# Two wide graph layers: own rows summed in the same PSUM area as the edges, the bias as the last slot of every tile

### What does this kernel compute?

```
def _gcn_conv(x, src, dst, norm, w, b, n):
    h = x @ w
    msg = norm[:, None] * h[src]
    return segment_sum(msg, dst, num_segments=n) + b
# norm = dinv[src] * w_edge * dinv[dst], with a self loop of weight 2 at every node
x = x + gcn(relu(layernorm(x)))          # 4 x _gcn_conv, relu between
x = x + relation_layer(relu(layernorm(x)))
```

### Which lines change?

The wide layers no longer have a separate area for the own rows. The five transposes write `p_sum` itself (now two buffers of two banks), and the sums are added on top; the doubling moves into the relu (`scale=2.0`), which ACT now takes straight from PSUM in two pieces, one per bank, and the edge weights are halved once in setup (`W0_`). The bias becomes an edge: lane 127 of every tile is kept free (`LIVE` = 127 slots per tile), its index is row N of the table, where the bias is stored once, and its one-hot row is the block's half roots, which SP loads straight into partition 127 of the one-hot buffer. The one-hots of spans 0 and 2 now share one area of 625 columns by column of the block, and the middle one has its own 475, whose lane 127 stays zero. The order of nodes in the one-hots is by column (c, p), built from `nodes_cp`; a sum is therefore six matmuls, three spans by two banks. `SPAN` 0 grows from 360 to 365 nodes. `twice`, the DVE addition, the two bias matmuls and the bf16 cuts of roots and biases are gone. `p_z` has two buffers.

```diff
-SPAN = ((0, 360), (150, BN), (365, BN))
+SPAN = ((0, 365), (150, BN), (365, BN))
+LIVE = P - 1
...
+                        for tab, vec in ((t1_tab, b1), (t2_tab, b2), (yn_tab, b3)):
+                            sp.dma_start(tab[N:N + 1, :], vec.rearrange("(a f) -> a f", a=1)).then_inc(s_load, 16)
...
-                        act.copy(scal[:, :, W0_:W0_ + G].rearrange("p b g -> p g b"), w[:, :, :])
+                        act.mul(scal[:, :, W0_:W0_ + G].rearrange("p b g -> p g b"), w[:, :, :], 0.5)
...
-                        c(dve.tensor_copy(src_slot[:, :, :].rearrange("p b g -> p g b"), s[:, :, :]))
+                        c(dve.tensor_scalar(src_slot[:, :, :].rearrange("p b g -> p g b"), s[:, :, :], bias_row[:, 0:1], None,
+                                            ALU.add))
...
-                        if first:
-                            cut_root(dve)
...
-                                    for a in range(3):
-                                        sp.dma_start(root_tab[bass.ds(b.round, 1), 3 * a:3 * a + 3, :]
-                                                     .rearrange("r k (m p) -> (r k m) p", p=BP),
-                                                     pieceT[:, :]).then_inc(s_pst, 16)
+                                    sp.dma_start(root_tab[bass.ds(b.n * COLS, ROOTS), :], pieceT[:, :]).then_inc(s_pst, 16)
...
-                p_sum = ps(name + "_p_sum", [P, 1024], ph)
-                p_own = ps(name + "_p_own", [P, 1024], ph)
-                p_z = ps(name + "_p_z", [P, 512 if narrow else 1024], ph)
+                p_sum = ps(name + "_p_sum", [P, 2, 2, 512], ph)
+                p_z = ps(name + "_p_z", [P, 2, 512 if narrow else 1024], ph)
...
+                BANKS = ((0, 3), (3, COLS))
...
-                                    sp.wait_ge(s_turn, b.n - (UNROLL - 1))
+                                    sp.wait_ge(s_mm, b.n - (UNROLL - 1))
                                 start_in_parts(sp, own[:, b.slot, :], rows_of(own_tab, b), s_own[b.slot])
-                                sp.dma_start(roots[:, b.slot, :],
-                                             root_tab[bass.ds(b.round, 1), :, b.slot * BN:(b.slot + 1) * BN]
-                                             .rearrange("r k n -> (r k) n")).then_inc(s_own[b.slot], 16)
+                            r = b.back(2)
+                            if r.has():
+                                if r.from_(2):
+                                    sp.wait_ge(s_mm, r.n - 1)
...
+                                sp.dma_start(oh[LIVE:P, r.par, 0:BN],
+                                             root_tab[bass.ds(r.n * COLS, COLS), :].rearrange("(a c) p -> a (c p)", a=1)
+                                             ).then_inc(s_rt[r.par], 16)
...
                             for g, (lo, hi) in enumerate(SPAN):
-                                ins = dve.tensor_scalar(oh[:, b.par, at[g]:at[g + 1]], nodes[:, lo:hi],
-                                                        sc[:, b.slot, D0 + g:D0 + g + 1], sc[:, b.slot, W0_ + g:W0_ + g + 1],
-                                                        ALU.is_equal, ALU.mult)
+                                ins = dve.tensor_scalar(
+                                    hot(b.par, g, 0, LIVE), nodes_cp[0:LIVE, :, lo // COLS:hi // COLS],
+                                    sc[0:LIVE, b.slot, D0 + g:D0 + g + 1], sc[0:LIVE, b.slot, W0_ + g:W0_ + g + 1],
+                                    ALU.is_equal, ALU.mult)
...
+                        dve.tensor_copy(nodes_cp[:, :, :], nodes[:, :].rearrange("e (p c) -> e c p", c=COLS)
+                                        ).then_inc(s_cp, 1)
+                        dve.memset(oh[96:P, :, :], 0.0).then_inc(s_cp, 1)
...
+                        def group(b):
+                            hold(pe, s_own[b.slot], (b.round + 1) * PARTS)
                             for c in range(COLS):
...
+                                pe.matmul(p_sum[:, b.par, k, at_c:at_c + BP], own[:, b.slot, c * H:(c + 1) * H],
+                                          ident[0:BP, 0:BP], is_transpose=True, start=at_c == 0, stop=False)
                             hold(pe, s_oh, b.n + 1)
                             hold(pe, s_g[b.slot], (b.round + 1) * 16 * G)
...
+                            hold(pe, s_rt[b.par], (b.round2 + 1) * 16)
+                            for g, (lo, hi) in enumerate(SPAN):
+                                for k, (first, last) in enumerate(BANKS):
+                                    mm = pe.matmul(sum_bank(b.par, k, lo // COLS, hi // COLS), rows[:, b.slot, g, :],
+                                                   hot(b.par, g)[:, first:last, :],
+                                                   start=False, stop=g == G - 1)
...
+                                group(t.back(-1))
+                            if t.has():
+                                product(t)
...
+                                for k, (first, last) in enumerate(BANKS):
+                                    ins = act.activation(hidT[:, t.par, first:last, :], sum_bank(t.par, k), ACT.Relu,
+                                                         scale=2.0)
```

More of the change, by code:

```diff
@@ L1393, in _ @@
                         stage(Step(0, 0))
-                        if first:
-                            act.wait_ge(s_cut, 5)
-                        else:
+                        if not first:
                             onehot(Step(0, 0))
@@ L1434, in wide_layer @@
             KW = DI
-            at = [sum(hi - lo for lo, hi in SPAN[:g]) for g in range(G + 1)]
+            APART = 1
+            LENT = SPAN[APART][1] - SPAN[APART][0]
             with ExitStack() as ph:
@@ L1614, in _ @@
                             place_indices(act, Step(0, b), idx, s_ix, s_g)
[L1615 removed]
+                        for b in range(3):
                             stage(Step(0, b))
[L1617 removed]
                         run_steps(act, step, ahead=1, drain=0 if narrow else 2)
```

184 lines of the change are left out of this document (60 added, 124 removed).

### What does the profiler show before the change?

The page is one execution under the profiler, slowest core; times in us unless marked ns, Lnnn a source line. Parts: engine busy times, 40 slices in busy tenths (PEclk is TensorE's granted clock), DMA queues, the critical chain, the costliest instruction groups (busy, mean ns, idle before and its releaser), DMA issues. The chain is left out here.

```text
span 3539.6 us, 79976 instructions
## 1 busy us (share of the span) xinstructions
PE 2688.1 (76%) x17203; PEld 2269.6 (64%) x17203; DVE 2271.4 (64%) x5478; ACT 1517.5 (43%) x4527; POOL 2467.0 (70%) x2473
## 2 busy tenths in 40 slices
PE   1448888888999999989999999634334347777776
PEld 0438888887788888868888887533333336566665
DVE  8964445444666666655555555355566568888887
ACT  3104444444344433333333333455555535555555
POOL 1637777775777777757777777577777757777776
PEclk9999999999999999999999999755555559999999
DMA  5223333333777777755555555211111111111111
GB/s 106 56 61 85 90 92 93 95 90 99 192 202 201 202 203 204 205 164 135 136 135 136 139 135 135 45 18 17 18 18 18 18 16 17 17 16 17 16 17 17
DMA packets 296155, 325.02 MB, mean 92 GB/s; under 512 B 173243, under 2 KB 199624, under 8 KB 296047
## 3 DMA queue, kind: packets, MB, share of 16 engines
q1 hardware_dynamic: 192409, 191.86, 20.3%
q0 software_dynamic: 78208, 80.61, 14.7%
q10 hardware_dynamic: 25494, 52.07, 3.8%
HBM read 193.78 MB, written 131.30 MB: 92 GB/s over the span
## 5 line engine op out<-in xcount | busy, mean ns | idle before, releaser
L1046 POOL DMA_INDIRECT l_rows<-t,l_idx x960 | 954.3, 994 | 421.5 <-issue 343.3
L1046 POOL DMA_INDIRECT l_rows<-y_narrow,l_idx x960 | 932.0, 971 | 353.9 <-issue 266.5
L1285 PE MATMUL l_acc<-l_rowx,l_oh 128*125 128x80 f32 x1920 | 381.7, 354 | 488.0 <-DVE l_s L1239 442.6
L1563 PE MATMUL l_p_sum<-l_oh,l_rows 128*128 128x315 f32 (+4 forms) x3200 | 706.0, 367 | 4.5 <-DMA l_rows<-t,l_idx 4.2
L1285 PEld LDWEIGHTS l_acc<-l_rowx,l_oh 128*125 128x125 f32 x1920 | 337.2, 261 | 533.8 <-issue 532.5
L1046 POOL DMA_INDIRECT rl_rows<-h_and_dot,rl_idx x480 | 488.0, 1017 | 171.1 <-issue 138.7
L1598 ACT ACTIVATE l_ownT<-l_p_own 128x625 f32<-128x625 f32 x320 | 222.1, 694 | 827.8 <-DVE l_hiddenT L1515 737.6
L1515 DVE TENSOR_TENSOR l_hiddenT<-l_p_sum,l_ownT 128x310 f32<-128x310 f32 (+1 forms) x640 | 279.7, 478 | 446.7 <-PE l_p_sum L1563 441.5
L1563 PEld LDWEIGHTS l_p_sum<-l_oh,l_rows 128*128 128x128 f32 x3200 | 500.6, 191 | 101.7 <-issue 7.7
L1193 DVE TENSOR_TENSOR l_rowx<-l_rows,l_scalars 128x240 f32<-128x240 f32 x320 | 131.0, 409 | 480.4 <-DMA l_rows<-y_narrow,l_idx 456.5
L1503 DVE TENSOR_SCALAR l_oh<-nodes,l_scalars 128x360 f32<-128x360 f32 (+2 forms) x960 | 431.3, 503 | 12.3 <-ACT l_scalars L1592 12.3
(11 more groups left out here) (194 smaller groups left out, 4029.3 us busy)
## 6 DMA issues: line engine op xcount, KB each, us to landing
l_own<-t SPq DMA_DIRECT2D x320, 280.0 KB
t<-l_post SPq DMA_DIRECT2D x160, 280.0 KB
t<-l_post ACTq DMA_DIRECT2D x160, 280.0 KB
l_rows<-y_narrow,l_idx POOLq DMA_INDIRECT x960, 2.4
l_rows<-t,l_idx POOLq DMA_INDIRECT x960
l_own<-t SPq DMA_DIRECT2D x320, 32.5 KB
rl_rows<-h_and_dot,rl_idx POOLq DMA_INDIRECT x480, 2.5
h_and_dot<-l_h SPq DMA_DIRECT2D x40, 166.0 KB
```

The costliest lines, as they stand in the source:

```text
L1046: pool.indirect_dma_start(out=rows[:, b.slot, g, :], out_offset=None, in_=tab, in_offset=bass.IndirectOffsetOnAxis(ap=idx[:, b.slot, g:g + ...
L1285: mm = pe.matmul(acc[0:BP, t.par, 0:BC], oh[:, t.slot, g, :], rowx[:, t.par, g, :], start=g == 0, stop=g == G - 1)
L1563: mm = pe.matmul(p_sum[:, out_at:out_at + hi - lo], rows[:, b.slot, g, :], oh[:, b.par, oh_at:oh_at + hi - lo], start=k < 2, stop=k > 2)
```

### How fast was the old version?

| what | us |
|---|---|
| median of three runs | 3534.36 (3534.35 to 3544.5) |
| the profiled execution | 3541.74 |
| its span, first to last instruction | 3539.6 |

### What was predicted before the run?

PE bounds l1 and l2 at 4.18 us per block; after the change POOL does, at 3.87 and 3.90. Savings of 54 + 49 + 2 = 105 us from 3534.4 give 3430 us, eight-in-ten range 3385 to 3475.

### Did it help?

Faster: a run takes 4.0% less time than it did.

| kernel | median, us | runs |
|---|---|---|
| before | 3536.37 (3534.35 to 3544.5) | 4 |
| after | 3396.31 (3395.1 to 3398.07) | 4 |

The ratio is 0.960, with a 95% interval of 0.9584 to 0.9617: 140 us less, where 105 were forecast. The profiled execution of the changed kernel took 3398.07 us, its span is 3395.9.

What follows compares the result with a forecast made beforehand.

Steps and rivals of the forecast that it cites:

- the likeliest case: Wide layers: a POOL-set pace of 3.80 to 3.95 us per block, 3430 us, own range 3405 to 3455, chance 0.61.
- PE is the bound before, and the bias work is what goes.: Layers l1 and l2: PE bounds at 4.18 us per block; dropping the bias saves 0.37, leaving 3.64 to 3.72.
- Its pace is 3.87 and 3.90, if the one-hots disturb it as much as now.: POOL's three gathers per block in l1 and l2: 3.87 and 3.90 us, range 3.75 to 3.95.
- POOL undisturbed: Rival, wide layers: the new one-hots no longer slow gathers, 3.75 us per block, 43 us less, 3387 us; chance 0.17.
- The rule weighed: Middle one-hot on DVE: by the skill's sections it would leave the two-port mode, take longer and leave POOL alone.
- I take the near one: Root row load ahead of PE's sums: lands after 3.9 to 5.5 us against 5.5 available; near end taken, well covered.
- Relu, DVE, ACT covered.: Per block: relu pieces at most 1.43 us, three one-hots at most 1.8; neither ACT nor DVE holds PE up.
- Drain: End of l1 and l2, after POOL's last gather: 8.8 and 8.2 us to the result, then 6.3 and 7.3.
- Start and setup: Before l1: 2 us credited, between 0 and 4, for l0's dropped root cutting and bias stores; setup adds under 1.
- Slower: Rival, wide layers: slower if the mean gather exceeds 1.09 us; 3867 us if all take 1.44; chance 0.03.
- gain eaten: Rival, wide layers: PE at 3.94 us plus a late root row, within 10 us of before, 3534; chance 0.03.
- clock, fallback: Rivals: PE clock at 0.50 gives 7.4 us per block, 4560 us; or edges without slots take the general path; together 0.02.

Runs made afterwards that it cites:

- the kernel before with gapped rows: Kernel before with its three one-hots reading node numbers from a copy in five rows with a gap, outputs single runs: 3536.78 us, ratio 1.0001.
- the kernel with a second small DMA: Changed kernel with all three wide-layer one-hots written as one run each, so the root row comes in two DMAs per block: 3420.77 us, ratio 0.9662.

### Why the prediction came out as it did

The time, 3396.31 us, lies in the range (3385 to 3475) and outside the likeliest case's own (3405 to 3455). Direction and mechanism held; the gain was 140 us and not 105, and the step that failed is a size: POOL's pace after the change, forecast at 3.87 and 3.90 us per block and measured at 3.77.

**PE is the bound before, and the bias work is what goes.** Held, and shown from both ends: 114 us come from taking the two matmuls out of the kernel before, 105 are lost by putting their work back into the changed one. PE's block was forecast at 3.64 to 3.72 us and is 3.57. The sums were right (1.90 against 1.92), and so was the product at its lower end (1.11 against 1.11); the transposes, taken as unchanged at 0.63, are 0.54 in the block shown, where no bf16 matmul stands behind them.

**"Its pace is 3.87 and 3.90, if the one-hots disturb it as much as now."** This is the term that was mis-sized: it is 3.77 in both layers. 479 steps were put at 618 and 623 us and took 602.0 and 602.2. That is 16 + 21 = 37 of the 39 us by which the saving between the spans (143.7) passes the forecast 105; the other terms below nearly cancel. The condition in the sentence was where the care was missing. Part of the gathers' length was gone as soon as POOL set the pace: with the bias matmuls out and the one-hots as they were it ran at 3.84. The larger part went with the form of the one-hots, 3.84 to 3.75 in the kernel before without its bias matmuls. The rows of before were taken as the price of a one-hot whatever its form and whoever sets the pace.

**The rival "POOL undisturbed", at 3387 with a chance of 0.17,** is what happened, nearly in full (3.77, not 3.75). The argument against it, that the means of the gathers are 40 to 50 ns above 0.95 "in every stage", misread: that holds for l1 and l2 (39 and 51 ns), while the narrow layers are 21 above and the relation layer 67. It was also a weak one: the other stages have other DVE instructions, and say nothing about whether a one-hot in the new form disturbs.

**The rule weighed** pointed to that rival, and the forecast gave it too little weight. What the runs show first: where the middle one-hot is read in five rows and written as one run it takes 751 ns and the mean gather 949; with its output in five padded rows 573 and 960; with all one-hots of the kernel before out of the fast form the mean gather is 945 ns and the longest 964. The Trainium skill, "VectorE: DVE Perf Modes", section "Mode 2×_2P — use both read ports for one tensor", asks for outermost counts that are even, or odd and equal; the one-hots of 475 columns went as it says, 513 to 595 ns in the mean with one run or five rows on both sides, 751 to 759 with five rows in and one run out. The Trainium skill, "SBUF — State Buffer", section "Who interferes with whom", says that such an operation and GpSimd shut each other out, and that outside the two-port modes an operation with at most one SBUF input does not contend: the trace of the kernel before with gapped rows agrees, with 944 ns the median and 964 the maximum of 960 gathers. By the first section only the middle one-hot left the two-port mode in the changed kernel, and there the mean gather is still 949 and not 945. With nothing in the rows against it, this rival should have been the likeliest case.

**"I take the near one" for the root row.** The wait was nearly covered, not fully: 3.2 us in 580, at most 0.6 at a time. How close it was to its deadline is shown by the kernel with a second small DMA, where the wait became 34.6 us.

**Relu, DVE, ACT covered.** Held: of 580 us DVE is idle 219.5 and ACT 316.4 until PE's sums. The relu in two pieces took 482 + 376 ns; at most 1.43 us had been allowed. The three one-hots took 533 + 751 + 490 = 1774 ns, just under the 1.8 us that were allowed from the fast form.

**Drain.** The time from a layer's last gather to the next layer's first was put at 15.1 and 15.5 us and is 16.5 and 18.7; before it was 21.5 and 21.8. This took 5 us of the surplus back.

**Start and setup.** 2 us were forecast ahead of l1, 3.8 came. The 5.3 us from l3 on were not in the sum at all. Neither is clear of scatter: the first gather of l1 starts at 883.81 and 883.76 us in the two repetitions of the changed kernel, and at 883.55 in the kernel before with gapped rows; from the first gather of l3 on the repetitions took 1277.7 and 1276.0 us, where the changed kernel took 1274.5.

**Slower, gain eaten, clock, fallback.** None came. The clock was 0.98 and 0.96 in l1 and l2.

### What carries over to other kernels?

When the bound passes to another engine, its pace after the change is not its pace now: ask which instructions beside it change their form, not only which go. Where GpSimd's gathers set the pace, a VectorE instruction with time to spare was better slow and out of their way than fast and in it; five rows read and one run written did it here. Look at the longest gather beside the mean to see whether it helped. Differences of a few us between two kernels are best read from the stage that the edit touches: here the stretches outside it moved by as much. And an edit that is worth nothing alone (here 1.0001) may be worth 25 us once another one has moved the bound.

### What did the hardware show that I had not expected?

**Both sides pay for the meeting.** The slow form of the 475 column one-hot takes 751 to 759 ns in the mean in every kernel shown. The fast form varies: 595 ns in l1 of the kernel before, but 513 in its l2, where instead the 360 column one is long. The groups of that l2, 1600 to 2180 us:

```profile
L1503 DVE TENSOR_SCALAR l_oh<-nodes,l_scalars 128x360 f32<-128x360 f32 x139 | 89.1, 641 | 0.0
L1503 DVE TENSOR_SCALAR l_oh<-nodes,l_scalars 128x475 f32<-128x475 f32 x139 | 71.4, 513 | 0.0
```

360 columns take longer than 475 there, and as long as the 638 ns of the slow form in the kernel with gapped rows, so the duration must hold a wait. That the wait is for a gather, and that the phase between DVE and POOL decides which one-hot has it, is how I read it; no run isolates it.

**Gathers are long in the relation layer too.** In the relation layer the mean gather is 1.01 us in the changed kernel, as it was 1017 ns before. Two groups of that layer, 2770 to 3350 us:

```profile
L1033 POOL DMA_INDIRECT rl_rows<-h_and_dot,rl_idx x442 | 447.1, 1012 | 134.6 <-issue 125.8 <-DVE rl_msgx L1724 8.8
...
L1684 DVE TENSOR_TENSOR rl_type<-nodes,rl_scalars 128x270 f32<-128x270 f32 x147 | 64.9, 442 | 80.5 <-ACT rl_scalars L1648 79.6
```

This operation, one of several that run beside the gathers there, has two inputs in SBUF and is none of the one-hots of this study. Whether it is the cause was not tried.

**A short bf16 matmul pair between float32 ones** cost 0.54 us per block where its own start to start time is 0.37: the pieces before and behind it were 0.09 and 0.08 longer in the l1 blocks shown.
